# A row of maxima scaled by the product that transposes it, and a reordered start

## What was changed

The scaling leaves VectorE: the transposing product has single-precision operands, with a matrix that holds -1/64 on the diagonal in place of the unit matrix, and takes the combined maxima themselves. The start of the first image is reordered: the images' data are loaded first, the transposes of the feed-forward's matrices come behind those of the image, the normalised units have a buffer each, the turned copies of the queries are read from PSUM with their bias, the bias row is split ahead of the projections, and the splitting of the four last weights comes behind the projections. In the first image only, the products with relative positions come two steps later among those of V (`with_v`). The diff, cut to its core (the staging buffers of the start move accordingly):

```diff
@@ -114,7 +113,7 @@
     m.mxp = sb("mxp", [P, 2, 2, NT], F32)
-    m.nm = sb("nm", [P, 2, NT], F16)
+    m.minus = sb("minus", [P, P], F32)
@@ -141,26 +139,27 @@
         sp.sem_inc(self.stored, STORES)
+        sp.dma_start(self.m.xin[:, :, :], d.x_tiles[0]).then_inc(s["first_in"], 16)
+        sp.dma_start(self.cpin, d.c_proj_1).then_inc(s["ffn_in"], 16)
         sp.dma_start(self.c1in, d.c_fc_1.rearrange("(i p) a -> p i a", p=P)).then_inc(s["ffn_in"], 16)
-        sp.dma_start(self.cpin, d.c_proj_1).then_inc(s["ffn_in"], 16)
-        sp.dma_start(self.m.xin[:, :, :], d.x_tiles[0]).then_inc(s["first_in"], 16)
-        for i, r in enumerate((d.rel_h, d.rel_h, d.rel_w, d.rel_w)):
-            sp.dma_start(self.rel2[:, i, :], r).then_inc(s["rel_in"], 16)
...
             sp.dma_start(self.stage[i % self.NS], src).then_inc(self.loads[i % self.NS], 16)
+            if i == NC_ - 1:
+                for j, r in enumerate((d.rel_h, d.rel_h, d.rel_w, d.rel_w)):
+                    sp.dma_start(self.rel2[:, j, :], r).then_inc(s["rel_in"], 16)
@@ -180,30 +179,29 @@
-        act.wait_ge(s["cp_mm"], NF)
-        nc.scalar.activation(m.cp[:, :, :], m.ps[:, 4, 0:NF * FA].rearrange("p (a b) -> p a b", a=NF), ACT.Copy).then_inc(s["cp_out"], 1)
-        act.wait_ge(s["c1_mm"], NF)
-        for r in range(2):
-            nc.scalar.activation(m.c1[r * FA:(r + 1) * FA, :], m.ps[0:FA, 1:4, :].rearrange("p a b -> p (a b)"), ACT.Copy).then_inc(s["c1_hi"], 1)
...
             norm.copy(act, n, n)
+        act.wait_ge(s["cp_mm"], NF)
+        nc.scalar.activation(m.cp[:, :, :], m.ps[:, 7, 0:NF * FA].rearrange("p (a b) -> p a b", a=NF), ACT.Copy).then_inc(s["cp_out"], 1)
...
             norm.high(act, n)
+        act.wait_ge(s["c1_mm"], NF)
+        for r in range(2):
+            nc.scalar.activation(m.c1[r * FA:(r + 1) * FA, :], m.ps[0:FA, 1:4, :].rearrange("p a b -> p (a b)"), ACT.Copy).then_inc(s["c1_hi"], 1)
...
         for i in range(2 * NPAIR):
-            if self.NS + i < len(self.pieces):
-                self.weight_high(act, self.NS + i)
-            qkv.pair_high(act, i)
-            if i < NPAIR:
-                for parity in range(2):
-                    act.wait_ge(qkv.s["hi"], qkv.s.at("hi", 2 * i + parity + 1))
-                    dst, src = qkv.turned(0, i, parity)
-                    nc.scalar.activation(dst, src, ACT.Copy).then_inc(qkv.s["turned_hi"], 1)
-        act.wait_ge(s["lo_done"], len(self.pieces))
+            for parity in range(2):
+                qkv.pair_high(act, i, (parity,))
+                if i < NPAIR:
+                    dst, _ = qkv.turned(0, i, parity)
+                    rows = own(parity)
+                    nc.scalar.activation(dst, qkv.out2(i)[rows, :].rearrange("p (h w) -> p w h", w=IMG), ACT.Identity,
+                                         bias=m.bqk[rows, i:i + 1]).then_inc(qkv.s["turned_hi"], 1)
+        for i in range(self.NS, len(self.pieces)):
+            self.weight_high(act, i)
@@ -212,8 +210,6 @@
         nc.vector.memset(m.kc[0:1, NPAIR:NH, :], MSCALE)
-        dve.wait_ge(s["c1_hi"], 2)
-        nc.vector.tensor_tensor(m.c1[2 * FA:3 * FA, :], m.ps[0:FA, 1:4, :].rearrange("p a b -> p (a b)"), m.c1[0:FA, :], ALU.subtract).then_inc(s["c1_lo"], 1)
@@ -235,8 +231,10 @@
             norm.normalise_dve(dve, n)
-            if n % 2 == 1:
-                norm.low_dve(dve, n)
+            if n == 3:
+                norm.low_dve(dve, 1)
+        norm.low_dve(dve, 3)
+        norm.low_dve(dve, 5)
@@ -244,22 +242,26 @@
         nc.vector.tensor_tensor(m.rel_lo[:, :, :], self.relf, m.rel_hi[:, :, :], ALU.subtract)
+        dve.wait_ge(s["c1_hi"], 2)
+        nc.vector.tensor_tensor(m.c1[2 * FA:3 * FA, :], m.ps[0:FA, 1:4, :].rearrange("p a b -> p (a b)"), m.c1[0:FA, :], ALU.subtract).then_inc(s["c1_lo"], 1)
         dve.wait_ge(s["biases_in"], 16 * 6)
+        dve.wait_ge(s["bv_made"], 1)
+        nc.vector.tensor_copy(m.bv16[0:1, :], m.bv[0:1, :])
+        nc.vector.tensor_copy(m.bv16[IMG:IMG + 1, :], m.bv[IMG:IMG + 1, :]).then_inc(s["bias_hi"], 1)
+        dve.wait_ge(s["bias_hi"], 1)
+        nc.vector.tensor_tensor(m.bv16[IMG:IMG + 1, :], m.bv[IMG:IMG + 1, :], m.bv16[IMG:IMG + 1, :], ALU.subtract).then_inc(s["bias_lo"], 1)
         for i in range(2 * NPAIR):
-            if 4 + i < len(self.pieces):
-                self.weight_low(dve, 4 + i)
-            qkv.pair_low(dve, i)
+            for parity in range(2):
+                if i < NPAIR:
+                    dve.wait_ge(qkv.s["turned_hi"], 2 * i + parity + 1)
+                qkv.pair_low(dve, i, (parity,))
...
                 nc.vector.tensor_copy(m.ka0[other(h), slot(h) + p, :], m.ka0[other(h), slot(h), :])
-        nc.vector.reduce_sum(m.f2sum[:, :], m.cf2[:, :], AX.X)
-        dve.wait_ge(s["bv_made"], 1)
-        nc.vector.tensor_copy(m.bv16[0:1, :], m.bv[0:1, :])
-        nc.vector.tensor_copy(m.bv16[IMG:IMG + 1, :], m.bv[IMG:IMG + 1, :]).then_inc(s["bias_hi"], 1)
-        dve.wait_ge(s["bias_hi"], 1)
-        nc.vector.tensor_tensor(m.bv16[IMG:IMG + 1, :], m.bv[IMG:IMG + 1, :], m.bv16[IMG:IMG + 1, :], ALU.subtract).then_inc(s["const_dve"], 1)
+        nc.vector.reduce_sum(m.f2sum[:, :], m.cf2[:, :], AX.X).then_inc(s["const_dve"], 1)
+        for i in range(4, len(self.pieces)):
+            self.weight_low(dve, i)
@@ -304,10 +306,10 @@
             norm.low(pool, n)
-        for t in (m.ident16[:, :], m.identb[:, :], m.mask_kq[:, :], m.mask_qk[:, :], m.spread[:, :]):
+        for t in (m.minus[:, :], m.identb[:, :], m.mask_kq[:, :], m.mask_qk[:, :], m.spread[:, :]):
             fill(t, 0.0)
-        for t in (m.ident16[:, :], m.identb[:, :]):
-            carve(t, ALU.not_equal, 1.0, 0, [[-1, P]], 1)
+        carve(m.minus[:, :], ALU.not_equal, -1.0 / MSCALE, 0, [[-1, P]], 1)
@@ -322,36 +324,38 @@
         pe.wait_ge(s["ident_made"], 1)
+        pe.wait_ge(s["first_in"], 16)
+        for n in range(2 * NC_):
+            norm.transposes(pe, n, n).then_inc(norm.s["transposed"], 1)
...
         for i in range(NF):
-            nc.tensor.transpose(m.ps[:, 4, i * FA:(i + 1) * FA], self.cpin[:, i * P:(i + 1) * P], m.ident[0:FA, 0:FA]).then_inc(s["cp_mm"], 1)
-        for i in range(NF):
-            nc.tensor.transpose(m.ps[0:FA, 1 + i // 4, (i % 4) * P:(i % 4 + 1) * P], self.c1in[:, i, :], m.ident[:, :]).then_inc(s["c1_mm"], 1)
-        pe.wait_ge(s["first_in"], 16)
-        for n in range(2 * NC_):
-            if n == 1:
-                pe.wait_ge(s["c1_lo"], 1)
-                pe.wait_ge(s["c1_hi"], 2)
-            if n == 4:
-                pe.wait_ge(s["cp_out"], 1)
-            norm.transposes(pe, n, n).then_inc(norm.s["transposed"], 1)
+            nc.tensor.transpose(m.ps[:, 7, i * FA:(i + 1) * FA], self.cpin[:, i * P:(i + 1) * P], m.ident[0:FA, 0:FA]).then_inc(s["cp_mm"], 1)
...
         norm.means(pe, 6).then_inc(norm.s["mean_mm"], 1)
+        pe.wait_ge(s["cp_out"], 1)
...
                              start=True, stop=True).then_inc(s["rel_mm"], 1)
+        for i in range(NF):
+            nc.tensor.transpose(m.ps[0:FA, 1 + i // 4, (i % 4) * P:(i % 4 + 1) * P], self.c1in[:, i, :], m.ident[:, :]).then_inc(s["c1_mm"], 1)
...
                 pe.wait_ge(s["rel_out"], 1)
+            if i == 2:
+                pe.wait_ge(s["c1_lo"], 1)
+            if i >= 4:
+                pe.wait_ge(qkv.s["turned_hi"], 2 * (i - 2))
             qkv.pair_products(pe, i, channel_ready=norm.ready if i == 0 else None)
-        pe.wait_ge(s["lo_done"], len(self.pieces))
+        pe.wait_ge(s["bias_lo"], 1)
         pe.wait_ge(s["made"], 1)
-        pe.wait_ge(s["const_dve"], 1)
+    def ready(self, pe):
+        pe.wait_ge(self.s["lo_done"], len(self.pieces))
+        pe.wait_ge(self.s["const_dve"], 1)
@@ -457,25 +462,28 @@
+    def held(self, n):
+        return (self.m.hT, self.m.lT)[n % 2][:, n // 2, :].bitcast(F32)
@@ -807,8 +813,8 @@
             _, h = u
-            pe.wait_ge(s["nm"], s.at("nm", h + 1))
-            mm = nc.tensor.transpose(m.ps[0:NT, bank, 0:P // 2].bitcast(F16), m.nm[:, h % 2, :], m.ident16[:, :])
+            pe.wait_ge(s["combined"], s.at("combined", h + 1))
+            mm = nc.tensor.matmul(m.ps[0:NT, bank, 0:P], m.mxp[:, h % 2, 0, :], m.minus[:, :], start=True, stop=True, skip_group_check=True)
@@ -955,7 +961,7 @@
                 dve.wait_ge(s["row"], s.at("row", 16 * h))
-            nc.vector.tensor_copy(m.rowt[:, :], m.ps[0:NT, bank, 0:P // 2].bitcast(F16)).then_inc(s["free"], 1)
+            nc.vector.tensor_copy(m.rowt[:, :], m.ps[0:NT, bank, 0:P]).then_inc(s["free"], 1)
@@ -983,8 +989,6 @@
         nc.vector.tensor_tensor(m.mxp[:, h % 2, 0, both], m.mxp[:, h % 2, 0, both], m.mxp[:, h % 2, 1, both], ALU.max).then_inc(s["combined"], 1)
-        dve.wait_ge(s["combined"], s.at("combined", h + 1))
-        nc.vector.tensor_scalar(m.nm[:, h % 2, :], m.mxp[:, h % 2, 0, :], -1.0 / MSCALE, None, ALU.mult).then_inc(s["nm"], 1)
@@ -1370,6 +1374,9 @@
```

(43 more changed lines are left out.)

## The computation

```python
x = x + _L0_conv_ref(_gn(x), qkv_w, qkv_b, proj_w, proj_b, rel_pos_h, rel_pos_w)
t = _to_tokens(x)
t = t + _L1_attn_ref(_ln_t(t), Wq, Wk, Wv, Wo, bo)
t = t + _L1_ffn_ref(_ln_t(t), c_fc_1, c_fc_2, c_proj_1, c_proj_2)
# in layer 0, per image and head (6 heads of 64):
attn = jnp.einsum('bqd,bkd->bqk', q * SCALE, k)     # 1024 x 1024 scores
attn = attn + rel_h[:, :, :, :, None] + rel_w[:, :, :, None, :]
attn = jax.nn.softmax(attn, axis=-1)                # subtracts each row's maximum
```

## Baseline

| what | before |
|---|---|
| time, median of 3 runs | 2991.14 us |
| time of the profiled execution | 2980.41 us |
| span of the profiled execution | 2978.4 us |
| TensorE matmul (PE) busy | 2666.8 us, 90% |
| VectorE (DVE) busy | 2062.7 us, 69% |
| ScalarE (ACT) busy | 2051.0 us, 69% |
| GpSimd (POOL) busy | 1726.2 us, 58% |
| chain that ended last | PE 45%, POOL 17%, DVE 16%, issue 11%, ACT 10% |

### Profiler output for the unedited kernel

How to read it: one execution, slowest core, us unless ns; L and a number is a source line. 1 busy time by engine, 2 the same in 40 slices (tenths; PEclk the granted TensorE clock), 3 DMA queues, 4 the chain that set the end, 5 groups by cost and what they waited for, 6 DMA issues and landing times.

```text
span 2978.4 us, 69056 instructions
## 1 busy us (share of the span) xinstructions
PE 2666.8 (90%) x29020; PEld 1562.5 (52%) x29020; DVE 2062.7 (69%) x3769; ACT 2051.0 (69%) x2427; POOL 1726.2 (58%) x1181
## 2 busy tenths in 40 slices
PE   6899988999889998899988999889988999889995
PEld 3455644556446564465635656356553555536562
DVE  6775767767676667767777587675776758767574
ACT  6676856868568586685766866577666687668683
POOL 5364764747547375573755746457464665647463
PEclk8899999999999999999999999899999999999997
DMA  3000001000100001000010000100002000010000
GB/s 120 23 2 2 2 12 54 2 1 2 34 32 2 1 2 43 23 2 1 2 43 23 2 1 2 44 23 2 1 2 65 2 2 1 1 44 2 2 2 22
DMA packets 32756, 48.15 MB, mean 16 GB/s; under 512 B 5152, under 2 KB 32032, under 8 KB 32448
## 3 DMA queue, kind: packets, MB, share of 16 engines
q1 hardware_dynamic: 30944, 43.13, 4.4%
q10 hardware_dynamic: 1504, 0.61, 0.1%
HBM read 30.95 MB, written 12.58 MB: 15 GB/s over the span
## 4 chain that ended last, share of the span: by engine, by line
PE 45%; POOL 17%; DVE 16%; issue 11%; ACT 10%; DMA 0%; POOLq 0%; ACTq 0%; SPq 0%; DVEq 0%
POOL pl L994 16%; PE ps L547 10%; PE ps L881 7%; PE ps L671 5%; PE ps L842 4%; PE ps L851 4%; PE ps L806 4%; PE ps L844 3%; DVE mxp L950 3%; ACT qa L655 2%; DVE stats L1110 2%; DVE x L1106 2%; ACT p L926 2%; PE ps L1085 2%; ACT ph L912 2%
## 5 line engine op out<-in xcount | busy, mean ns | idle before, releaser
L994 POOL TENSOR_TENSOR pl<-p,ph 128x1024 f16<-128x1024 f32 (+2 forms) x672 | 1088.3, 1632 | 426.1 <-ACT ph L912 418.2
L950 DVE TENSOR_REDUCE mxp<-ps 128x1 f32<-128x512 f32 (+2 forms) x1344 | 778.5, 625 | 258.4 <-PE ps L806 253.0
L926 ACT ACTIVATE p<-ps 128x1024 f32<-128x1024 f32 (+1 forms) x672 | 640.5, 953 | 170.4 <-PE ps L851 169.1
L912 ACT ACTIVATE ph<-p 128x1024 f16<-128x1024 f32 (+1 forms) x672 | 669.3, 996 | 21.4
L881 PEld LDWEIGHTS ps<-v,ph 128*128 128x128 f16 x9600 | 506.2, 97 | 130.9 <-issue 29.9
L881 PE MATMUL ps<-v,ph 128*128 128x65 f16 (+1 forms) x9600 | 531.0, 194 | 18.7 <-POOL pl L994 18.7
L881 PE MATMUL ps<-v,pl 128*128 128x65 f16 x4800 | 509.0, 192 | 0.0
L881 PEld LDWEIGHTS ps<-v,pl 128*128 128x128 f16 x4800 | 446.7, 99 | 0.0
L994 DVE TENSOR_TENSOR pl<-p,ph 128x512 f16<-128x512 f32 (+1 forms) x336 | 284.2, 846 | 183.8 <-ACT ph L912 182.5
L851 PE MATMUL ps<-qc,kc 65*128 65x512 f16 (+3 forms) x1344 | 381.8, 365 | 0.0
L686 POOL TENSOR_TENSOR v<-o,v 128x384 f16<-128x384 f32 x128 | 113.3, 890 | 442.1 <-ACT o L682 442.1
(11 more groups left out here) (188 smaller groups left out, 5152.9 us busy)
## 6 DMA issues: line engine op xcount, KB each, us to landing
xin<-in_x SPq DMA_DIRECT2D x8, 1536.0 KB, 7.0
x<-in_x SPq DMA_DIRECT2D x8, 1536.0 KB, 7.1
out<-x SPq DMA_DIRECT2D x16, 768.0 KB, 3.6
qc<-rowt SPq DMA_DIRECT2D x96, 2.0 KB
o<-in_L_conv_qkv_w SPq DMA_DIRECT2D x2, 576.0 KB, 9.3
p<-in_L_conv_qkv_w SPq DMA_DIRECT2D x1, 576.0 KB, 10.8
x<-in_L_attn_Wq SPq DMA_DIRECT2D x1, 576.0 KB, 11.8
x<-in_L_attn_Wk SPq DMA_DIRECT2D x1, 576.0 KB, 12.5
```

Of the source, the lines that this page charges most:

```text
L912: self.nc.scalar.activation(m.ph[:, i % RING, :, 0:w], m.p32[:, i % RING, :, 0:w], ACT.Copy).then_inc(self.s["hi"], 1)
L926: nc.scalar.activation(m.p32[:, i % RING, :, 0:w], m.ps[:, 2 * (i % 2):2 * (i % 2) + 2, 0:w], ACT.Exp, scale=SCALE).then_inc(s["exp"], 1)
L950: nc.vector.reduce_max(m.mxp[:, h % 2, kh, qt:qt + 1], m.ps[:, bank, 0:w], AX.X).then_inc(s["free"], 1)
L994: engine.tensor_tensor(m.pl[:, i % RING, part, 0:w], m.p32[:, i % RING, part, 0:w], m.ph[:, i % RING, part, 0:w], ALU.subtract).then_inc(s ...
```

## Timing with the edit

The edit saved 1.5% of the run time.

The kernel after the change takes 2940.59 us (median of six runs, 2937.81 to 2942.19), the kernel before 2989.05 us in its six runs (2973.71 to 2993.95). The ratio is 0.9849, with a 95% interval of 0.9831 to 0.9867: about 45 us faster by the ratio. The two medians lie 48.5 us apart, as the six runs of the kernel before spread over 20 us. The profiled execution has a span of 2938.0 us against 2978.4 us.

The account below looks back on a forecast made before the run. The start was taken as bound by a chain through DMA, PE, ACT and DVE with PE idle; it gives 6 + 8 + 7 - 4 = 17 us, the steady part no net change: 2974 us, range 2959 to 2986.

Parts of the forecast that it names:

- the start: First image's chain through DMA, PE, ACT and DVE, and its V products: 6 + 8 + 7 - 4 = 17 us less.
- the steady part: Rows after the start: longer product against VectorE, one operation lighter, coming earlier to its next work; no net change, 8 us either way.
- three gains: In the start: chain to first maxima 6 us, turned copies from PSUM with weights behind 8, V products' bias-row wait 7.
- The work put back: In the start: weights ahead of the V products and later relative products return some 4 us of the gains.
- Head 0 of each image: Head 0's chain loses the 0.17 us scaling, about 0.2 us with handing over: 1.6 us out of eight waits of 19.6 us.
- The single-precision product: Transposing product of each row becomes two instructions: 0.15 us more per row, 96 rows, at most 14 us if PE bounds everywhere.

## Afterwards

### Why the prediction was right about the start and wrong about the steady part

The direction was right, and the time was missed: 2974 us with a range of 2959 to 2986 was forecast, 17 us less than before, and 2940.59 us was measured, about 45 us less. The main cause of the measured gain is one that the prediction set at nothing: in the first seven images, taking the scaling of 0.17 us off VectorE lets VectorE's next subtraction start ahead of GpSimd's, where it takes 0.69 us in place of 2.63. With the scaling put back as work that nobody reads, all else as after the change, the kernel took 2979.45 us in place of 2940.59, and the subtraction 2.63 us again.

**The start, forecast at 17 us less.** Right in kind, a little too large. With the reordered start alone the kernel took 2967.89 us, a ratio of 0.9953 (0.9938 to 0.9968), about 14 us. Its three gains were forecast at 21 us together, and the V products begin 20.6 us earlier. Of the parts, the image's transposes ended 5.1 us earlier, but the first product of the projections began only 2.8 us earlier (31.76 us in place of 34.53); a turned copy read from PSUM took 1.10 us in place of 1.96; and the wait of the V products for the bias row is gone. The work put back was forecast at 4 us and took some 7, up to the first product that transposes maxima, which came 13.5 us earlier (10.6 us in the trace with the start alone). The first product with relative positions came at 66.87 us where it was 80.72: two more V products now stand ahead of it, and one of them waits 2.97 us for ACT, which splits the last weights first.

**Head 0 of each image, forecast at 1.6 us less.** The product that transposes a head's maxima is that head's row. TensorE's eight waits before the row of head 0 of layer 0 went from 19.6 us to 18.3 us: 1.3 us.

**The single-precision product, estimated at 0.15 us more per row and at most 14 us.** It is two instructions of together 0.39 us where the half-precision one had 0.22. Between the kernel with the old scaling and old product and the one with the scaling idle and the new product, both with the new start, lie 0.0033 of the time, about 10 us. The size was about right.

**The steady part, forecast at no net change.** This is the step that failed. The prediction saw that TensorE sat idle for 28.2 us before 38 rows until VectorE freed their bank, and said that VectorE, one operation lighter, would come to its next work earlier. It gave that lead no price of its own: it was to cancel against the longer product, within 8 us either way. It did not ask why VectorE was late there, and the answer stood in the timeline of before: a subtraction of 2.63 us beside others of 0.69 us on the same shapes, ending 0.55 us behind GpSimd's. The kernel with the scaling put back idle shows what the lead is worth: 0.0137 of the time, about 41 us. Less the 10 us of the product and with the 14 us of the start, that is the 45 us measured; the sum closes by construction, as the three come from the same ratios. The traces are a second witness: TensorE's idle time between the rows of heads 1 and 3 of layer 0 was 5.1 us in each of the first seven images before the change, 1.4 us after it, and 5.0 us with the scaling put back idle.

The last image bears the cause out. There, without a group norm of a next image, GpSimd started 0.37 us behind VectorE's subtraction already before the change, and the stretch between layer 0's first and its sixth row stayed at 103.9 us (103.5 before). In the other images, behind the scaling for heads 2 and 3, GpSimd started 0.06 to 0.07 us ahead of the subtraction in 13 of 14 places (0.42 in one), and the subtraction ended 0.55 us after GpSimd's in all 14. So the scaling's 0.2 us were enough to decide who came first.

Part of the price came by TensorE's clock. In four of the first seven images before the change, the granted clock fell to the lower level, 1.2 GHz, for 3.4 us right behind the row of head 3, after TensorE had waited 1.97 us for VectorE, and the stretch from that row to the row of head 4 took 25.8 us. In the other three, with the same wait, it stayed at 2.4 GHz, and the stretch took 24.2 us. After the change that wait is gone, the clock stays up there in every image, and the stretch takes 24.3 us. With the scaling idle it fell in all seven, and the stretch took 25.4 to 26.4 us. By these stretches that is some 6 us of the gain, and some 11 of the 41 us.

Two further runs bear on the mechanism. With the scaling kept in the kernel before but issued behind the subtraction, the subtraction took 0.69 us, but the scaling then stood behind GpSimd and took 2.10 us, and the kernel took 3014.06 us, 1% more than before. With GpSimd's operation of 128x1024 split into two of 128x512 in the kernel before, VectorE's subtraction took 1.66 us, ending 0.55 us after GpSimd's first half, and the kernel took 2961.40 us, a ratio of 0.9930: VectorE waits for the end of GpSimd's running instruction.

The Trainium skill, page "SBUF — State Buffer", section "Who interferes with whom", has the rule: an instruction of VectorE with two inputs in SBUF contends with one of GpSimd that reads SBUF, and "Issue order, not op shape, decides who blocks." The trace agrees: 2.63 against 0.69 us for VectorE, and 2.55 against 2.15 us for GpSimd, by who was first.

### What to carry to other kernels

When an engine's operation shows two durations for one shape, find out what stood beside it in the slow cases before pricing any operation ahead of it: here 0.2 us on VectorE decided over 1.9 us. The price of a small operation is then what it pushes the next one into, and an idle copy of it, put back with nobody reading it, measures that in one run. Where VectorE and GpSimd both read SBUF at the same point of a loop, shorter instructions on GpSimd limit what a lost start costs, here 1.66 in place of 2.63 us.

### What the runs showed of the hardware

An instruction of VectorE that is held shows no idle time: its recorded duration grows, from 0.69 to 2.63 us for 128x512, and from 0.17 to 2.10 us for a scaling of 128x8. So VectorE's busy time of 2062.7 us before the change held time in which it did nothing; the 336 subtractions alone took 40.3 us less after it. GpSimd pays too when it comes second (2.55 in place of 2.15 us): its 672 subtractions were busy for 1096.1 us in place of 1088.3 after the change, while the kernel became faster.

A strided read that turns 64x1024 took ACT 1.94 us (median of six) from half-precision values in SBUF, and 1.10 us from single-precision values in PSUM, as long as a copy in order (1.11 us).
